# Step 0 of the second batch as three exact one-pass products, on a reordered front

## The diff under test

The second batch's step 0 becomes sixteen main products (high by high, low by low) and eight middle ones, joined as in the later steps; the main sums stand in banks 6 and 7 and the middle sums in banks 4 and 5, where the first batch's projection stood. The step loop of ScalarE and VectorE now runs from step 1. On the front the two weights are loaded ahead of x and split at once, each wide Gram row is finished before the next is begun, and the transposes, norms and rows of the second batch change places.

```diff
+        first_main_ps = [bank[6], bank[7]]
+        first_mid_ps = [bank[4], bank[5]]
...
-        RIGHT_ORDER = (2, 0, 1)
+        RIGHT_ORDER = ((2, 0, 1), (0, 2, 1))
...
 # SyncE
+            for s in range(W_COUNT):
+                sp.dma_start(w_sb[:, s, :, :], ...)
             for b in range(B):
                 sp.dma_start(x_sb[b][:, :, :], ...)
-            for s in range(W_COUNT):
-                sp.dma_start(w_sb[:, s, :, :], ...)
...
 # GpSimd
+            pool.wait_ge(w_hi_ready, W_COUNT)
+            for s in range(W_COUNT):
+                pool.wait_ge(w_ninth_ready, s + 1)
+                nc.gpsimd.tensor_tensor(w_neg_lo[:, s, :, :], ...)
             for r in range(2):
                 columns = slice((r + 1) * P, N)
                 pool.wait_ge(norm_row_copied[0], 1)
...
             late_keys(0)
             first_p(0)
             first_p(1)
+            pool.wait_ge(w_neg_lo_ready, W_COUNT)
+            w_middle(0)
             late_keys(1)
+            for t in range(CT):
+                p_mid_tile(1, t, 0)
             add_self(0)
-            (w_neg_lo and w_mid of both weights)
             add_self(1)
+            w_middle(1)
...
 # ScalarE
+            nc.scalar.mul(taken_bias[:, :], nc.const_aps.tensor(1.0, [P, 1], F32), TAKEN_BIAS).then_inc(bias_ready, 1)
+            act.wait_ge(bias_ready, 1)
             act.wait_ge(first_loaded, 16)
             for t in range(DT):
                 act.wait_ge(xyz_loaded[0][t], 16)
                 nc.scalar.mul(xyz_hi[t], xyz_sb[0][:, t, :], SHRINK / ROOT_UP).then_inc(xyz_hi_ready, 1)
+            act.wait_ge(w_loaded, 16 * W_COUNT)
+            high(0)
+            high(1)
+            ninth(0)
+            ninth(1)
             late_grams(0)
+            late_right(0)
+            copy_norm_row(0)
             scale_gram(0)
-            copy_norm_row(0)
+            first_parts(0, 0)
             scale_gram(1)
-            late_right(0)
-            first_parts(0, 0)
             first_parts(0, 1)
...
+            copy_norm_row(1)
+            p_hi_tile(1, 0, 0)
+            p_hi_tile(1, 1, 0)
+            make_near(0, 0)
+            late_right(1)
...
+            scale_main(1, 0, 0)
             seed(1, 0)
+            scale_main(1, 1, 0)
+            make_near(1, 2)
+            split_hi(1, 0, 0)
+            make_near(1, 3)
             seed(1, 1)
...
 # VectorE
-            for t in range(DT - 1):
-                split_xyz(t)
+            split_xyz(0)
             mid_xyz(0)
+            split_xyz(1)
             mid_xyz(1)
-            split_xyz(DT - 1)
+            split_xyz(2)
+            split_xyz(3)
+            mid_xyz(2)
             half_norms(0)
-            for t in range(2, DT):
-                mid_xyz(t)
+            mid_xyz(3)
...
             nearest(1, 0)
+            p_neg_lo_tile(1, 0, 0)
+            p_neg_lo_tile(1, 1, 0)
             right_keys(1, 1)
             nearest(1, 1)
             nearest(1, 2)
-            first_split_lo(0, 0)
+            first_split_lo(0)
             nearest(1, 3)
-            first_split_lo(0, 1)
-            first_split_lo(1, 0)
+            first_split_lo(1)
+            join(1, 0, 0)
+            join(1, 1, 0)
+            split_lo(1, 0, 0)
...
 # TensorE
+            def first_main(h):
+                for t in range(CT):
+                    for part, ready, weight in ((p_hi, p_hi_ready, w_hi), (p_neg_lo, p_neg_lo_ready, w_neg_lo)):
+                        pe.wait_ge(ready[1], nth(0, t, 1))
+                        for i in range(HALF):
+                            mm = nc.tensor.matmul(first_main_ps[h][:, i * C:(i + 1) * C],
+                                                  part[1][:, t, rows(h * HALF + i)], weight[:, 0, t, :], ...)
+                mm.then_inc(main_done[1], 1)
+
+            def first_mid(h):
+                pe.wait_ge(lo_ready[0], h + 1)
+                for t in range(CT):
+                    pe.wait_ge(p_mid_ready[1], nth(0, t, 1))
+                    for i in range(HALF):
+                        mm = nc.tensor.matmul(first_mid_ps[h][:, i * C:(i + 1) * C], p_mid[1][:, t, rows(h * HALF + i)],
+                                              w_mid[:, 0, t, :], ...)
+                mm.then_inc(mid_done[1], 1)
...
             for r in range(2):
                 for t in range(DT):
                     pe.wait_ge(xyz_hi_ready, t + 1)
                     wide(right_ps[0][r], r, xyz_hi[t], start=(r == 0 and t == 0))
+                if r == 0:
+                    spread_norms(0)
                 for t in range(DT):
                     pe.wait_ge(xyz_neg_lo_ready, t + 1)
                     mm = wide(right_ps[0][r], r, xyz_neg_lo[t])
                 mm.then_inc(right_main_done, 1)
-                if r == 0:
-                    pe.wait_ge(consts_ready, 3)
-                    spread_norms(0)
-            for r in range(2):
                 for t in range(DT):
                     pe.wait_ge(xyz_mid_ready, t + 1)
                     mm = wide(right_mid_ps[r], r, xyz_mid[t])
...
             for t in range(DT):
                 diag(1, t)
-                if t >= 1:
-                    transpose_keys(0, t - 1)
+                if t < NT - 1:
+                    transpose_keys(0, t)
...
             for t in range(DT):
-                right(1, 2, t)
-            for t in range(DT):
-                if t == DT - 1:
+                if t == DT // 2:
                     spread_norms(1)
                 right(1, 0, t)
             for t in range(DT):
+                right(1, 2, t)
+            for t in range(DT):
                 right(1, 1, t)
...
-            first_project(0, 0, 0)
-            first_project(0, 0, 1)
+            first_project(0, 0)
             pe.wait_ge(keyT_copied[1], 1)
             transpose_keys(1, 1)
             transpose_keys(1, 2)
+            first_project(0, 1)
             for i in range(HALF):
-                first_project(0, 1, i)
+                first_project(1, i)
             pe.wait_ge(keyT_copied[1], NT - 1)
-            for h in range(2):
-                for i in range(HALF):
-                    first_project(1, h, i)
-            for b in range(B):
-                pe.wait_ge(near_ready[b], NT)
-                pe.wait_ge(seeded[b], CT)
-                for o in range(CT):
-                    mix(b, o, 0)
+            pe.wait_ge(w_hi_ready, 1)
+            pe.wait_ge(w_neg_lo_ready, 1)
+            first_main(0)
+            first_main(1)
+            pe.wait_ge(w_mid_ready, 1)
+            first_mid(0)
+            pe.wait_ge(near_ready[0], NT)
+            pe.wait_ge(seeded[0], CT)
+            mix_half(0, 0, 0, 0)
+            first_mid(1)
+            mix_half(0, 0, 0, 1)
+            mix(0, 1, 0)
+            pe.wait_ge(near_ready[1], NT)
+            for o in range(CT):
+                pe.wait_ge(seeded[1], o + 1)
+                mix(1, o, 0)
```

More of the change, by code:

```diff
@@ L125, in graph_blocks_kernel @@
         consts_ready = sem("consts_ready")
+        bias_ready = sem("bias_ready")
         diag_done = sems("diag_done", B)
@@ L183, in tiles_of, with nth @@
             return slice(h * HALF, (h + 1) * HALF)
-        def nth(s, i):
-            return (s - 1) * 2 + i + 1
+        def nth(s, i, b=0):
+            return (s - (1 - b)) * 2 + i + 1
         @block.sync
@@ L333, in first_parts @@
                 act.wait_ge(x_loaded[b], 16)
-                nc.scalar.activation(x_over[b][:, t, :], x_sb[b][:, t, :], ACT.Relu).then_inc(x_parts_ready[b], 1)
+                up = UP if b == 1 else 1.0
+                nc.scalar.activation(x_over[b][:, t, :], x_sb[b][:, t, :], ACT.Relu, scale=up).then_inc(x_parts_ready[b], 1)
                 nc.scalar.activation(x_under[b][:, t, :], x_sb[b][:, t, :], ACT.Relu,
-                                     scale=-SLOPE).then_inc(x_parts_ready[b], 1)
+                                     scale=-SLOPE * up).then_inc(x_parts_ready[b], 1)
             def high(s):
@@ L348, in p_hi_tile @@
             def p_hi_tile(b, t, s):
-                act.wait_ge(p_up_ready[b], nth(s, t))
+                if s is FIRST:
+                    act.wait_ge(right_done[0], 3)
+                    act.wait_ge(p_ready[1], t + 1)
+                else:
+                    act.wait_ge(p_up_ready[b], nth(s, t))
                 nc.scalar.mul(p_hi[b][:, t, :], p_up[b][:, t, :], SHRINK / UP).then_inc(p_hi_ready[b], 1)
             def scale_main(b, h, s):
-                act.wait_ge(main_done[b], nth(s, h))
-                nc.scalar.mul(main_up[b][:, tiles_of(h), :], main_ps[h][:, :].rearrange("q (t c) -> q t c", c=C),
+                act.wait_ge(main_done[b], nth(s, h, b))
+                ps = first_main_ps if s is FIRST else main_ps
+                nc.scalar.mul(main_up[b][:, tiles_of(h), :], ps[h][:, :].rearrange("q (t c) -> q t c", c=C),
                               1.0 + EPS).then_inc(main_up_ready[b], 1)
             def split_hi(b, h, s):
-                act.wait_ge(proj_ready[b], nth(s, h))
```

(73 more changed lines are left out.)

72 lines of the change are left out of this document (32 added, 40 removed).

## What the kernel has to compute

```python
def block_stack(xyz, points, w_center, w_neighbor):      # b=2, d=512, n=512, c=256
    sq = jnp.sum(xyz * xyz, axis=1)
    d2 = sq[:, :, None] + sq[:, None, :] - 2.0 * jnp.einsum('bdn,bdm->bnm', xyz, xyz)
    _, idx = jax.lax.top_k(-d2, 8)                        # 8 nearest points, itself among them
    for i in range(4):
        p = where(points >= 0, points, 0.01 * points)
        g = p[:, :, idx]
        c = einsum('oi,bin->bon', w_center[i], p)
        gn = einsum('oi,bikn->bokn', w_neighbor[i], g)
        points = (c + gn.sum(axis=2)) / 9.0 + points
    return points

x = block_stack(ctx, x, w, w)       # both weights are the same two 256x256 matrices' stack
x = block_stack(ctx, x, w, w)       # eight steps in all, on the same neighbours
```

## The kernel as it stood

| | |
|---|---|
| median of 3 runs | 134.0 us (133.42 to 134.13) |
| profiled execution, its own time | 133.22 us |
| its span | 131.4 us |
| TensorE busy (PE) | 128.0 us, 97% |
| VectorE busy (DVE) | 95.4 us, 73% |
| ScalarE busy (ACT) | 90.0 us, 69% |
| GpSimd busy (POOL) | 54.4 us, 41% |
| chain that ended last | PE 97% |

### One profiled run, no edit

One profiled execution on the slowest core, in us unless ns is written; L12 is line 12 of the kernel. 1 busy time (PEld: TensorE's weight loads), 2 busy tenths in 40 slices (PEclk: granted clock), 3 DMA queues, 4 the chain that ended last, 5 costly groups with the idle time before them and its releaser, 6 DMA issues.

```text
span 131.4 us, 2219 instructions
## 1 busy us (share of the span) xinstructions
PE 128.0 (97%) x777; PEld 114.0 (87%) x777; DVE 95.4 (73%) x173; ACT 90.0 (69%) x168; POOL 54.4 (41%) x57
## 2 busy tenths in 40 slices
PE   7999999999999999999999999999999999999991
PEld 2999978888899889988998899889988998899881
DVE  0496997892777977887688768876987598759701
ACT  0909998998666866776677667666766676677640
POOL 2005985895356036503650365037403740374000
PEclk9999999999999999999999999999999999999999
DMA  4998142242000000000000000000000000000044
GB/s 140 299 385 293 29 80 56 42 82 40 0 5 0 0 0 0 0 0 0 0 0 0 0 0 0 5 0 0 0 0 0 0 0 0 0 5 0 0 160 160
DMA packets 7462, 5.85 MB, mean 45 GB/s; under 512 B 4640, under 2 KB 5664, under 8 KB 7456
## 3 DMA queue, kind: packets, MB, share of 16 engines
q1 hardware_dynamic: 7168, 5.38, 13.3%
q10 hardware_dynamic: 288, 0.39, 0.9%
HBM read 3.67 MB, written 1.05 MB: 36 GB/s over the span
## 4 chain that ended last, share of the span: by engine, by line
PE 97%; DVE 0%; issue 0%; DVEq 0%
PE bank L714 43%; PE bank L655 20%; PE bank L662 10%; PE bank L609 6%; PE bank L647 5%; PE bank L615 5%; PE bank L622 3%; PE bank L745 2%; PE bank L725 1%; PE bank L641 1%; PE bank L629 1%; DVE x_sb L594 0%; DVEq L593 0%
## 5 line engine op out<-in xcount | busy, mean ns | idle before, releaser
L221 POOL TENSOR_TENSOR p_mid<-p_hi,p_neg_lo 128x512 fp32r<-128x512 f32 x28 | 36.3, 1297 | 51.1 <-DVE p_neg_lo L522 51.1
L714 PE MATMUL bank<-near,proj_hi 128*128 128x512 f32 x124 | 38.5, 392 | 0.0
L714 PE MATMUL bank<-near,proj_lo 128*128 128x512 f32 x124 | 38.2, 389 | 0.0
L522 DVE SCALAR_TENSOR_TENSOR p_neg_lo<-p_hi,p_up 128x512 fp32r<-128x512 f32 x28 | 19.4, 693 | 15.4 <-ACT p_hi L350 14.7
L350 ACT ACTIVATE p_hi<-p_up 128x512 fp32r<-128x512 f32 x28 | 17.7, 633 | 16.4 <-DVE p_up L515 16.4
L714 PEld LDWEIGHTS bank<-near,proj_lo 128*128 128x128 f32 x124 | 23.3, 188 | 5.0
L714 PEld LDWEIGHTS bank<-near,proj_hi 128*128 128x128 f32 x124 | 22.8, 188 | 4.3
L359 ACT CAST proj_hi<-xyz_sb 128x512 fp32r<-128x512 f32 x28 | 17.2, 620 | 8.7 <-DVE xyz_sb L530 8.7
L515 DVE SCALAR_TENSOR_TENSOR p_up<-bank,p_slope 128x512 f32<-128x512 f32 x28 | 19.2, 686 | 3.2 <-ACT p_slope L346 3.2
L655 PE MATMUL bank<-w_neg_lo,p_neg_lo 128*128 128x256 f32 x112 | 21.4, 283 | 0.0
L655 PE MATMUL bank<-w_hi,p_hi 128*128 128x256 f32 x112 | 21.4, 283 | 0.0
(11 more groups left out here) (62 smaller groups left out, 115.5 us busy)
## 6 DMA issues: line engine op xcount, KB each, us to landing
xyz_sb<-in_ctx_dram SPq DMA_DIRECT2D x6, 256.0 KB, 6.9
x_sb<-in_x_dram SPq DMA_DIRECT2D x2, 512.0 KB, 6.1
out_dram<-x_sb SPq DMA_DIRECT2D x3, 256.0 KB, 2.0
w_sb<-in_fside_BxSxS_dram SPq DMA_DIRECT2D x2, 256.0 KB, 6.8
xyz_sb<-in_ctx_dram ACTq DMA_DIRECT2D x1, 256.0 KB, 3.9
out_dram<-x_sb SPq DMA_DIRECT2D x2, 128.0 KB, 1.7
xyz_sb<-in_ctx_dram SPq DMA_DIRECT2D x1, 128.0 KB, 2.2
xyz_sb<-in_ctx_dram ACTq DMA_DIRECT2D x1, 128.0 KB, 2.2
```

Source lines behind the costliest of these rows:

```text
L221: nc.gpsimd.tensor_tensor(p_mid[b][:, t, :], p_hi[b][:, t, :].bitcast(F32), p_neg_lo[b][:, t, :].bitcast(F32), ALU.add).then_inc(p_mid_rea ...
L522: nc.vector.scalar_tensor_tensor(out=p_neg_lo[b][:, t, :], in0=p_hi[b][:, t, :].bitcast(F32), scalar=UP, in1=p_up[b][:, t, :], op0=ALU.mul ...
L714: mm = nc.tensor.matmul(points[b][o][:, :], part[:, m, rows(o)], near[b][:, m, :], start=False, stop=(h == 1 and part is proj_lo[b] and i ...
```

## Measured

The edit cost 1.8% of the run time.

The changed kernel takes 136.12 us as the median of 6 runs (135.67 to 136.61), against 133.88 us (133.36 to 134.13) before: 2.24 us more, a ratio of 1.018, 95% interval 1.0147 to 1.0213. The profiled execution after took 135.67 us and its span is 133.9 us, against 133.22 and 131.4. One run of the last experiment was slow, 138.33 us against 135.76 to 136.28 for its other three, and is left out of its median and ratio.

What follows compares the result with a forecast made beforehand. The prediction took TensorE, busy 97% of the span, to bound the kernel: 134.0 us less 0.45 for cheaper products plus 0.15 of waits gave 133.7 us, range 133.0 to 134.9.

Steps and rivals of the forecast that it cites:

- TensorE's gain: Second batch's step 0 on TensorE: sixteen records (3.33 us) become 24 one-record products (2.88 us), gaining 0.45 us.
- They fit only if the keys come earlier. They may: Added parts, some 0.6 us each on VectorE and ScalarE, fit off the path if VectorE's splits start sooner.
- Only its issued work and new waits count: On TensorE, busy 97% with a chain all its own, only issued work and new waits change the time.
- By my sums these mostly meet, with some 0.15 us of waits left: On the reordered front, earlier keys and later half norms, weight scalings and low parts nearly balance, adding 0.15 us.
- The strongest way to the other side: VectorE starts no sooner; TensorE waits for half norms before the first norm spread, about 1.05 us, giving 134.6 us.

Runs made afterwards that it cites:

- the last experiment: The changed kernel, products and all, with TensorE's old order put back for the second batch's Gram: 136.12 us, ratio 1.0169.

## Review

### Why the prediction was wrong

**The main cause.** The kernel became slower by 2.24 us (ratio 1.018) because TensorE, though 97% busy, runs on a schedule that VectorE and ScalarE set: it goes on when the second batch's keys, its last marks and step 1's activation are there. The change put 1.49 us of low parts (`p_neg_lo`, what rounding leaves over of the new products' inputs) onto VectorE between the second batch's searches for neighbours, and its new front makes TensorE ask for the first batch's keys before they exist (0.43 us of wait in the trace). Two experiments split it. With the new front and plain float32 products the kernel took 135.37 us, ratio 1.0096 (1.0062 to 1.0131): the reordered front alone costs about 1.3 us. With the products, but their two low parts cut to 8 columns, it took 135.38 us, ratio 1.0103 (1.0074 to 1.0131), against 1.018 for the whole change: the low parts cost about 1 us by the ratios (the cut ones still take 0.50 us in place of 1.49), and without them the products neither cost nor give anything that shows.

**TensorE's gain: right, 0.55 in place of 0.45 us.** The prediction valued sixteen float32 records at 3.33 us and 24 one-pass products at 2.88. With the low parts cut, the stretch from the transpose of the second batch's row 0 to step 1 took 14.29 us, against 14.84 before. The 24 products themselves took 3.04 us by their starts, 0.16 more than the 2.88; the rest of the gain lies in the records beside them.

**"They fit only if the keys come earlier. They may": this step failed.** The prediction let two low parts of about 0.6 us each fit beside the path, because VectorE would start sooner. VectorE did start 1.15 us sooner (4.08 against 5.23 us), but the first wide keys stayed 0.08 us behind the start of the second batch, since they wait for `gram_up` (ScalarE, behind TensorE's spread and low products) and `gram_less`, not for VectorE. So the 1.49 us went onto the searches whole: the keys of row 1 were made at 25.24 in place of 23.53 us, TensorE waited 0.46 us for them, the last `make_near` (ScalarE's turning of the last marks into `near`) began at 33.60 in place of 31.64, and step 1's slope (ScalarE's first part of that step's activation), with a seed (a copy of x into the sums) of 0.52 us now ahead of it, at 34.75 in place of 32.27. Step 1 on TensorE then took 6.33 us in place of 5.78.

**"Only its issued work and new waits count" left out that there was no room for a gain.** Before, the last high part of step 1 was ready at 40.21 us and TensorE took it at 40.59, but the low part that VectorE makes from it was ready at 40.94 and taken at 41.09. Those 0.15 us are the hand-over itself: in the changed kernel, where TensorE stands waiting for that low part, it takes it 0.16 us after its end (43.43 and 43.59). So a TensorE that comes 0.55 us sooner waits as much longer in step 1 unless VectorE and ScalarE come sooner too. The kernel with the cut low parts shows it: 0.55 us gained, and 0.58 lost in step 1 (6.36 against 5.78). From the start of step 1's slope on ScalarE to its first `mix` it is 10.74 us before the change, 10.74 after it and 10.75 with the low parts cut: in these the slope's start sets the end. With plain products on the new front it is 10.99, without a wait in step 1: there TensorE came last.

**"By my sums these mostly meet, with some 0.15 us of waits left": this term failed, at about 2.8 us.** The products gave 0.55 us and the kernel still lost 2.24, so the new waits and the longer front stand at about 2.8. In the changed kernel's trace about 1.0 us of it lies between the second batch's first diagonal product and the transpose of its row 0, in two places. TensorE transposes the first batch's row t after the second batch's diagonal tile t and no longer one tile later, and reaches its row 1 some 0.6 us before the keys (4.84 in place of 4.23 us for the stretch); the second spread of norms stands behind four records of row products and not fourteen, ahead of the half norms (5.98 in place of 5.64). TensorE's old order put back on the front with plain products gave 4.33 and 5.64 us and 134.58 us, ratio 1.0065 (1.0042 to 1.0087), so part of the front's cost is left even then. Nor is that order the cause by itself: the same edit on the whole change gave 136.12 us, ratio 1.0169 (1.0135 to 1.0203), nothing gained, because TensorE then waited 1.27 us at row 1's transposes for keys that came later still.

**The strongest way to the other side: a real one, half the size, and not the one that counted.** A wait for half norms ahead of the first spread of norms, put at 1.05 us, was 0.50 us in the front with plain products, where the first diagonal ended early (7.27 us), and did not show in the changed kernel's trace, where it ended at 8.36. The range, up to 134.9, had room for this one wait and for none at the later hand-overs.

**What stays open.** GpSimd's weight parts put behind the keys gave 136.37 us: the keys came 0.08 us sooner and the low parts took 2.24 us, so their early place was not what held the keys. What the early place costs with all else out of the way was not tried, nor a place for the low parts behind the last search. What makes up the 0.9 us that the front costs with plain products and TensorE's old order is not split by any run: its trace has 0.61 us more ahead of step 1, with a wait for row 1's keys, and a first diagonal that ended 0.55 us later (8.23 against 7.68). The 0.68 us by which the first diagonal ended later in the profiled execution lies inside what the eight traces show (7.27 to 8.72 us); how much of the median's 2.24 us it makes can't be told.

### What to carry to other kernels

An engine that is 97% busy with a chain of its own can still be on another engine's schedule: before crediting a saving, go along the next hand-overs and read how long the data had been ready when the engine took it. Look at every input and not at the first one: here the high part had been ready for 0.38 us, but the low part behind it for no longer than a hand-over takes, so none of the saving arrived. Side work on a second engine is priced by its place in that engine's order, not by its idle share (VectorE was 73% busy): between two searches on the way to the next step it costs its whole length. And a consumer that is moved ahead gains nothing unless its producer's own last input, here `gram_up`, moves as well.

### What the runs showed of the hardware

The pace of TensorE's first products turned at another moment in every trace. In the kernel before, 9 records of the first diagonal fell into 2.5 to 5.0 us and 25 into 5.0 to 7.7 (those that lie across the border count in both); in the front with plain products, whose first diagonal is the same program, the turn came at 4.2 us:

```profile
3.00:4.20 1.20, 1.20 (x6) 1.17 (x6) 0.13 (x1) 1.02 (x4) 0.00 (x0) 1.00 0.99 367
4.20:7.30 3.10, 3.10 (x30) 3.10 (x29) 3.03 (x5) 2.04 (x4) 0.00 (x0) 1.00 1.03 354
```

Columns are the window, its length, busy time and records of PE, PEld, DVE, ACT and POOL, the granted clock, DMA share and GB/s. Six records in 1.2 us, then 30 in 3.1, neighbours of the diagonal among them. With GpSimd's weight parts moved back the turn came at 7.0 us: 18 records of the diagonal in the 4.0 us before it, 16 in the 1.6 us behind. The engine had run the same warm-up products from about 0.77 us in each. The view prints a granted clock of 1.00 on either side. But in the five traces that hold a record of the granted clock, that record begins, at the full level (2.4 GHz), where the pace turns: at 5.19 us in the kernel before, at 4.23 and 6.97 in the two just named, at 3.87 and 4.99 in two others. Ahead of it there is no record, and the 1.00 of the view stands for none. The Trainium skill, "TensorE: Matmul & The Clock Gate", section "What's actually happening", says that TensorE starts throttled and that the moment of release is not tied to the start of the kernel and so moves from run to run; the five records agree with the moving (3.87 to 6.97 us). It is not all that moves the end of the first diagonal: in four of the eight traces TensorE also waited 0.22 to 0.37 us inside it for a tile of xyz that was still on its way by DMA.

VectorE's p_mid of 128x512, with both inputs in SBUF, took 0.69 us alone and 1.58 us in the changed kernel, where GpSimd's w_neg_lo ran at the same time (9.23 to 12.22 us); with w_neg_lo moved away it took 0.69 again. GpSimd's two w_neg_lo took 2.99 us beside it and 2.52 where they were moved. The Trainium skill, "GPSIMD Engine Reference", section "Specifications", says that GpSimd shares its SBUF interfaces with VectorE and that VectorE's instructions with two SBUF inputs contend; the traces agree.
